# Copying a picked group's digits from PSUM to SBUF before VectorE compares them

## The diff under test

Once per round ScalarE waits until the four transposes have written `digits`, copies the 128 x 512 bf16 tile into `digits_kept` in SBUF, and signals it. VectorE waits for this copy in place of the transposes, and its 49 compares read the tile in SBUF.

```diff
         mask_row = part([P, GE], BF16)
+        digits_kept = part([P, GE], BF16)
...
         digit_turned = sem("digit_turned")
+        digit_kept = sem("digit_kept")
...
                 def mixed():
+                    def keep_digits(i):
+                        act.wait_ge(digit_turned, i + 1)
+                        nc.scalar.copy(digits_kept, digits).then_inc(digit_kept, 1)
+
                     def keep_rows(g, b, uses):
...
                                 keep_rows(first_group - 1, 1, i * ((BLEND + 1) // 2) - 1)
+                        if not (isinstance(i, int) and i == BLENDS - 1):
+                            keep_digits(i + 1)
                         keep_rows(first_group + BLEND - 1, 0, i * ((BLEND + 1) // 2) + BLEND // 2)
...
+                    keep_digits(0)
                     blends(act, body, rest)
...
                         if q == 0:
-                            dve.wait_ge(digit_turned, i + 1)
+                            dve.wait_ge(digit_kept, i + 1)
                         for t in share(q):
                             wait(dve, hot_used, i * TILES + t - HOTS + 1)
-                            nc.vector.tensor_scalar(hot_src[:, t % HOTS, :], digits, t + 1.0, None, ALU.is_equal)\
+                            nc.vector.tensor_scalar(hot_src[:, t % HOTS, :], digits_kept, t + 1.0, None, ALU.is_equal)\
                                .then_inc(hot_made, 1)
```

## The computation

```python
msg = x[src] * edge_weight[:, None]
pooled = relu(msg @ pool_w.T + pool_b)
aggregate = segment_max(pooled, dst, num_segments=x.shape[0])
h = concatenate([x, maximum(aggregate, 0.0)], axis=-1)
out = relu(h @ final_w.T + final_b)
x = layernorm(x + out)
```

## The kernel as it stood

| | |
|---|---|
| time, median of 3 runs | 4088.97 us (4082.46 to 4090.41) |
| profiled execution, its time and span | 4083.44 us, 4081.6 us |
| busy: TensorE, VectorE, ScalarE, GpSimd | 83%, 66%, 43%, 71% of the span |
| compares of the change (L1467) | 1,960, 705.0 us busy, 2167 to 3967 us |
| gather issues of the third stage (L700, `idx_win`) | 1,452, 1376.4 us busy |
| 2500 to 3000 us, busy | PE 459.83, DVE 357.86, ACT 190.73, POOL 377.81 us |
| granted TensorE clock there | 0.98 |

### One profiled run, no edit

How to read it: one execution, slowest core, us unless ns; L and a number is a source line. 1 busy time by engine, 2 the same in 40 slices (tenths; PEclk the granted TensorE clock), 3 DMA queues, 4 the chain that set the end, 5 groups by cost and what they waited for, 6 DMA issues and landing times.

```text
span 4081.6 us, 87528 instructions
## 1 busy us (share of the span) xinstructions
PE 3397.6 (83%) x23126; PEld 2430.5 (60%) x23288; DVE 2696.8 (66%) x7878; ACT 1757.3 (43%) x4135; POOL 2900.7 (71%) x3061
## 2 busy tenths in 40 slices
PE   3498888888478888888667989999999899899983
PEld 1387777777367777777654555555555555555553
DVE  5666666665476666666466777767777777777766
ACT  4455555554155555555333333333333333333331
POOL 4577777776577777777526777777777777777775
PEclk9999999999679999999878999999999999999995
DMA  7222222222222222222214555555555555555552
GB/s 201 76 64 62 64 62 64 62 63 57 74 54 62 65 62 64 63 62 65 80 47 109 144 144 150 144 143 148 148 146 145 146 147 145 144 149 146 146 145 72
DMA packets 297274, 421.60 MB, mean 103 GB/s; under 512 B 70593, under 2 KB 186366, under 8 KB 297134
## 3 DMA queue, kind: packets, MB, share of 16 engines
q0 software_dynamic: 99632, 209.06, 21.3%
q1 hardware_dynamic: 197502, 211.07, 17.3%
HBM read 288.02 MB, written 131.85 MB: 103 GB/s over the span
## 4 chain that ended last, share of the span: by engine, by line
PE 55%; issue 12%; POOL 12%; DMA 10%; DVE 6%; ACT 3%; DVEq 0%; ACTq 0%; SPq 0%; POOLq 0%
PE bank_d L1085 21%; PE bank_a L970 15%; POOL got L700 11%; PE bank_d L983 7%; DMA got<-table,idx_win 5%; PE bank_c L1000 5%; PE bank_b L1053 3%; DMA got<-table,idx_turn 2%; PE bank_a L1061 2%; ACT got L855 2%; PE bank_c L1061 1%; POOL got L690 1%; DMA region<-dst_rows,head_idx 1%; DVE region L1410 1%; PE bank_c L1136 1%
## 5 line engine op out<-in xcount | busy, mean ns | idle before, releaser
L700 POOL DMA_INDIRECT got<-table,idx_win x1452 | 1376.4, 948 | 512.9 <-issue 367.6
L700 POOL DMA_INDIRECT got<-table,idx_turn x1392 | 1324.5, 951 | 473.9 <-issue 422.7
L1085 PE MATMUL bank_d<-region 128*128 128x512 bf16 x5718 | 1337.5, 384 | 8.9 <-issue 0.4
L1085 PEld LDWEIGHTS bank_d<-region 128*128 128x128 bf16 x5880 | 582.3, 99 | 632.1 <-issue 25.7
L1408 DVE TENSOR_SCALAR region<-bank_d,low_t 128x128 bf16<-128x128 bf16 x1856 | 519.0, 280 | 504.5 <-PE bank_c L1000 453.9
L1467 DVE TENSOR_SCALAR region<-bank_d 128x512 bf16<-128x512 bf16 x1960 | 705.0, 415 | 54.0 <-PE bank_d L1085 36.0
L1410 DVE TENSOR_SCALAR region<-bank_d,cell_t 128x343 bf16<-128x343 bf16 x1856 | 724.9, 391 | 0.2 <-issue 0.2
L1000 PE MATMUL bank_c<-region 128*128 128x343 bf16 x1856 | 603.9, 326 | 82.9 <-DVE region L1410 82.0
L811 ACT CAST region<-bank_c 128x343 bf16<-128x343 f32 x960 | 464.7, 506 | 448.7 <-PE bank_c L1000 435.4
L811 ACT CAST xin<-bank_c 128x343 bf16<-128x343 f32 x896 | 433.5, 506 | 387.0 <-PE bank_c L1000 376.1
L849 ACT COPY rows<-bank_b 128x512 f32<-128x512 f32 x403 | 236.3, 586 | 843.6 <-PE bank_b L1053 837.5
(11 more groups left out here) (178 smaller groups left out, 2035.8 us busy)
## 6 DMA issues: line engine op xcount, KB each, us to landing
scan_rows<-rows SPq DMA_DIRECT2D x403, 256.0 KB
mask<-max_mask SPq DMA_DIRECT2D x363, 128.0 KB
got<-table,idx_win POOLq DMA_INDIRECT x1452
got<-table,idx_turn POOLq DMA_INDIRECT x1392
col_rows<-rows SPq DMA_DIRECT2D x58, 192.0 KB
region<-in_edge_weight SPq DMA_DIRECT2D x40, 256.0 KB
table<-tab SPq DMA_DIRECT2D x14, 448.0 KB
region<-col_mask SPq DMA_DIRECT2D x58, 98.0 KB
```

What stands on the lines that cost most here:

```text
L700: nc.gpsimd.indirect_dma_start(got[:, s, c, :], None, table[k][:, :], bass.IndirectOffsetOnAxis(ap=window[:, c:c + 1], axis=0))\
L1085: a = nc.tensor.matmul(pick_bank, parts[:, n, t, :], hot_src[:, t % HOTS, :], start=(t == 0 and n == 0), stop=(t == TILES - 1 and n == 2))
```

## Expected

The prediction took GpSimd's gather issues to bound the last third. Faster compares alone would leave 4089 us; SBUF compares holding issues back would add 22 us, giving 4111 us, range 4083 to 4165 us.

## Timing with the edit

New time over old: 1.0067, so slower.

The changed kernel took 4113.94 us (median of 4 runs, 4109.81 to 4117.42) beside 4086.61 us of the kernel before on the same chip: a ratio of 1.0067, 95% interval 1.0049 to 1.0084. The profiled execution took 4112.75 us, with a span of 4111.0 us: 29.4 us more than before.

What follows compares the result with a forecast made beforehand.

Steps and rivals of the forecast that it cites:

- GpSimd sets the pace of the stage, and a faster compare gains nothing.: Last third: gather issues of 944 ns plus 0.30 us idle set the time; shorter compares alone leave 4089 us.
- ScalarE has room for the copies.: Copying the digits to SBUF each round: ScalarE can take 40 more copies, with no time added.
- A stretched index copy foretells the stretched issue.: VectorE's index copy (L1449) took 0.34 instead of 0.17 us beside a gather issue; SBUF compares should conversely hold issues back.
- its last 0.35 us: End part of a gather issue, thought to exclude SBUF-only VectorE instructions; a compare running when it begins would delay it.
- An SBUF compare takes 0.29 us.: Estimate for one VectorE compare from SBUF: 0.17 us from the index copy plus 0.12 us; from PSUM it took 415 ns.
- The size, 22 us,: Expected loss over the 1,452 gather issues, from the lower part of 11 to 65 us, at 0.17 us a compare.
- The sum: 1,960 compares excluding GpSimd 0.12 to 0.29 us cover 13% to 31% of 1,814 us; issues meeting one wait half.
- The way to the other side, that only VectorE waits,: Strongest counter-case at gather issues: GpSimd never waits for VectorE, time stays at 4088 us; within 0.2% had chance 0.35.

## Afterwards

### Why the prediction was right

The main cause: GpSimd's gather issues follow each other at 0.944 us and a fixed 0.30 us through the whole third stage, so what stretches one stretches the stage; and compares that read and write SBUF alone stretch them. The mean issue went from 948 to 967 ns, 27.5 us over 1,452 issues, of a span that grew by 29.4 us. With the compares alone moved to SBUF (the digits copied once, not per round) the kernel took 4116.22 us and with the copy alone 4086.11 us, where the kernel before, measured beside them, took 4087.89 us. The whole change took 4113.94 us beside 4086.61 us.

**GpSimd sets the pace of the stage, and a faster compare gains nothing.** Right. VectorE's compares fell from 415 to 302 ns, and the idle time in front of them rose from 54.0 to 168.9 us. With the kept digits in f32, where a compare takes 434 ns and VectorE gains nothing, the kernel is slower still, 4199.65 us: the loss does not come from VectorE being faster.

**ScalarE has room for the copies.** Right: 40 copies of 0.585 us, and the wait for them, changed the time by less than the interval (ratio 1.0000, 0.9990 to 1.0009), although 40 times 0.585 us, 23 us, looks like the loss.

**A stretched index copy foretells the stretched issue.** Right that it does, wrong on where. The sign was read from a VectorE copy of four columns that took 0.34 us in place of 0.17 and ended with a GpSimd issue. If the issue can keep such an instruction out, such an instruction should be able to keep the issue out; in the changed kernel 198 issues behind the first exceed 0.965 us, where 1 did before. The Trainium skill, "SBUF — State Buffer", section "Who interferes with whom", says that VectorE in its two-port modes on SBUF and GpSimd take one pair of ports in turn, the second waiting for the first to finish; the trace agrees in this, that the stage's first issue, held by a block of VectorE work, ended 0.80 us after five compares at the end of that block when they read SBUF (8.17 us after its start) and did not wait for them when they read PSUM (7.16 us).

The prediction took it that an issue is held at the start of its last 0.35 us, where the copy had been kept out. The traces show an earlier place: 176 of the 198 stretched issues end 0.80 to 0.83 us after the end of a VectorE instruction on SBUF, and an undisturbed one takes 0.944 us, so they were held some 0.13 us after their start.

**An SBUF compare takes 0.29 us.** Right: 289 ns median, 302 mean.

**The size, 22 us, came out for a partly wrong reason.** The sum let issues meet single compares, and wait half of one each. In it, 18% of the issues were to lose 0.085 us each. Measured, 14% lose 0.13 us each, and unevenly. Half of the loss comes from one place of each round, where five compares follow the four instructions that build the next digits, nine in a row on SBUF alone: 36 issues lose 0.38 us each there. With those five from PSUM the kernel took 4101.22 us, with only those five from SBUF 4099.78 us, before 4086.69 us. Elsewhere the wait came out about as the sum has it, 162 issues that lose 0.08 us each, but only 11% of the issues were hit. With PSUM and SBUF compares in turn throughout (49% from SBUF) it took 4090.85 us, 0.07% over the kernel before, an interval that includes no change (0.9997 to 1.0017). Two errors of the sum, too little for the place of nine in a row and too many issues hit elsewhere, offset each other; that 22 us came so near to the 27 measured is luck. Expectations that were built on the same sum missed: half the compares were expected to cost about half, and the f32 digits at most 77 us, where they cost 112.

**The way to the other side, that only VectorE waits,** did not come about, but it is near: with PSUM and SBUF compares in turn, GpSimd hardly waits (mean issue 951 ns, 948 before the change).

What stays open: whether the nine instructions hold an issue so long because they are nine, or because the digit instructions, which also read two scalars per partition, stand at their head. The digit instructions alone hold next to nothing (with all compares from PSUM no issue behind the first exceeded 1.00 us), but an equal run of compares without them was not tried. A run of six f32 compares, 2.36 us long, stretched the issue beside it by only 0.15 us, where the nine of the changed kernel, 2.12 us long, stretched one by 0.49; so length in time alone does not decide. The traces show when such an issue goes on. Of the 23 issues of the changed kernel above 1.25 us behind the first, 22 end either 0.12 us (13 of them) or 0.81 to 0.82 us (9) after the fourth of the five compares, behind which VectorE pauses for 0.06 us; in runs of compares elsewhere an issue goes on after one compare, though others follow at once. Why an issue goes on there and not here is not shown.

### What to carry to other kernels

Where GpSimd issues DMAs without a pause, its issue time sets the stage's pace, and a VectorE instruction that is moved from PSUM to SBUF can get faster at GpSimd's cost, as here: look for VectorE instructions on SBUF that end to the hundredth with a GpSimd issue before you move one. If the faster instruction is wanted for VectorE's sake, break runs of them with instructions on PSUM, here every other one: that kept 43% of what the compares had saved on VectorE (84 of 194 us busy) and the loss within the noise. And a sum that equals the loss (23 us of added copies) is no proof: each half of the change done alone settled it.

### What was not expected

- The loss is far from proportional to the compares: 200 of 1,960 carry half of it, and 960 in turn with PSUM ones a sixth (4.3 of 27.7 us).
- Digits in f32 made a compare 1.4 times as long (434 beside 302 ns) and the loss four times as large (113.9 beside 27.7 us of stage), with single issues of 2.57 us.
- Seven additions with f32 operands in SBUF held the stage's first issue in the kernel before too, which took 7.16 us where others take 0.944: what was left of a block of VectorE work when the first gather began, some 6 us, was lost there.
